# Feed-forward attention of a decoder: the norm ahead of the projections applied by ScalarE instead of VectorE

**Profile.** One profiled execution on the slowest core, in us unless ns is written; L12 is line 12 of the kernel. 1 busy time (PEld: TensorE's weight loads), 2 busy tenths in 40 slices (PEclk: granted clock), 3 DMA queues, 4 the chain that ended last, 5 costly groups with the idle time before them and its releaser, 6 DMA issues.

```text
span 1304.4 us, 30732 instructions
## 1 busy us (share of the span) xinstructions
PE 1212.0 (93%) x9953; PEld 981.6 (75%) x9953; DVE 926.4 (71%) x2791; ACT 804.6 (62%) x1629; POOL 711.3 (55%) x1279
## 2 busy tenths in 40 slices
PE   4999999999998798999999999999999999999996
PEld 3777777777776577777776799998777777768996
DVE  7799999988776878888986222125888888635553
ACT  5677777666664366666666555564666666664552
POOL 4555555664331157777778531432677775446553
PEclk9999999999999999999999999999999999999999
DMA  4887887425666455454452688797656565356763
GB/s 120 227 240 233 228 226 188 127 79 144 177 170 158 116 133 127 125 139 129 121 132 61 213 234 235 240 259 225 152 150 150 158 153 147 83 159 178 213 200 103
DMA packets 208579, 216.93 MB, mean 166 GB/s; under 512 B 46691, under 2 KB 157795, under 8 KB 208420
## 3 DMA queue, kind: packets, MB, share of 16 engines
q1 hardware_dynamic: 191088, 193.49, 55.0%
q0 software_dynamic: 6304, 14.43, 3.7%
q10 hardware_dynamic: 11028, 7.06, 1.7%
HBM read 126.90 MB, written 85.46 MB: 163 GB/s over the span
## 4 chain that ended last, share of the span: by engine, by line
PE 59%; DVE 14%; SPq 7%; issue 6%; DMA 5%; POOL 4%; ACT 4%; POOLq 0%; DVEq 0%; ACTq 0%
PE weights L1600 6%; PE scores L640 5%; PE weights L697 4%; PE values L736 4%; DVE negmax L1041 4%; SPq L479 4%; PE weights L702 3%; PE values L743 3%; PE scores L1584 3%; PE scores L1861 3%; DMA windows<-parts 3%; PE scores L649 3%; PE weights L1877 3%; PE tokens L672 2%; SPq L461 2%
## 5 line engine op out<-in xcount | busy, mean ns | idle before, releaser
L1197 POOL TENSOR_SCALAR_AFFINE_SELECT probs<-probs 128x256 f32<-128x256 f32 (+1 forms) x576 | 280.8, 493 | 219.5 <-ACT probs L886 216.3
L886 ACT ACTIVATE probs<-weights 128x512 f32<-128x512 f32 x448 | 264.6, 597 | 109.0 <-PE weights L697 85.7
L1041 DVE TENSOR_REDUCE negmax<-scores 128x4 f32<-128x512 f32 x384 | 260.9, 685 | 76.0 <-PE scores L640 62.6
L640 PE MATMUL scores<-keys,queries 128*128 128x512 f32 (+1 forms) x384 | 182.2, 477 | 4.3 <-issue 0.8
L886 ACT ACTIVATE probs<-weights,keybias 128x512 f32<-128x512 f32 x192 | 131.5, 688 | 62.4 <-PE weights L697 47.5
L697 PE MATMUL weights<-queries,keys 104*128 104x256 f32 x768 | 156.4, 286 | 1.1 <-issue 0.9
L697 PEld LDWEIGHTS weights<-queries,keys 104*128 104x128 f32 x768 | 137.8, 191 | 21.6 <-issue 3.5
L1045 DVE TENSOR_REDUCE negmax<-scores 128x2 f32<-128x512 f32 (+1 forms) x192 | 130.9, 686 | 24.9 <-PE scores L646 15.4
L702 PEld LDWEIGHTS weights<-queries,keys 104*128 104x128 f32 x768 | 112.4, 191 | 10.7 <-ACT probs L886 0.9
L702 PE MATMUL weights<-queries,keys 104*128 104x128 f32 x768 | 108.1, 264 | 0.5 <-ACT probs L886 0.5
L736 PE MATMUL values<-probs,v 128*32 128x256 f32 x1536 | 104.4, 390 | 2.7 <-POOL probs L1197 2.7
(11 more groups left out here) (289 smaller groups left out, 2720.5 us busy)
## 6 DMA issues: line engine op xcount, KB each, us to landing
windows<-parts SPq DMA_DIRECT2D x192, 192.0 KB
queries<-windows SPq DMA_DIRECT2D x64, 384.0 KB
hidden_room<-in_m_w SPq DMA_DIRECT2D x78, 256.0 KB, 3.1
out_room<-in_m_w SPq DMA_DIRECT2D x78, 256.0 KB, 3.2
keys<-windows SPq DMA_DIRECT2D x192, 96.0 KB
routed_rows<-zeros SPq DMA_DIRECT2D x64, 256.0 KB, 3.5
windows<-parts SPq DMA_DIRECT2D x64, 120.0 KB
expert_rows<-probs ACTq DMA_DIRECT2D x46, 128.0 KB
```

The lines of the kernel that those rows point to most:

```text
L640: i = pe.matmul(bank[:], queries[0:rows, s, t * P:(t + 1) * P], keys[0:rows, s::S4, half * P:(half + 1) * P], start=True, stop=True)
L886: act.activation(probs[:, n % RING], weight_banks[n % 2][:], ACT.Exp, scale=SCALE, **bias).then_inc(exp_done.sem, 1)
L1041: i = dve.tensor_reduce(most[:, part, s, :], bank[:].rearrange("p (a k) -> p a k", k=P), AX.X, ALU.max, negate=True)
L1197: pool.affine_select(out=block, in_=block, compare_op=ALU.is_ge, fill=0.0, base=0, pattern=[[0, heads], [1, P]], channel_multiplier=-1).th ...
```

**Starting point.**

| what | value |
|---|---|
| median of 3 runs | 1309.41 us (1305.33 to 1312.77) |
| the profiled execution | 1306.06 us |
| its span in the profile | 1304.4 us |
| TensorE matmul busy | 1212.0 us (93%) |
| VectorE busy | 926.4 us (71%) |
| ScalarE busy | 804.6 us (62%) |
| pool engine busy | 711.3 us (55%) |
| chain that ended last | PE 59%, DVE 14%, SPq 7%, issue 6%, DMA 5%, POOL 4%, ACT 4% |

**Computes.**

```python
def _ln(x, w, b):
    m = x.mean(-1, keepdims=True)
    v = x.var(-1, keepdims=True)
    return (x - m) / jnp.sqrt(v + 1e-05) * w + b

x = _layernorm(x + attention(x))                 # 16 heads of 8, causal
x = _layernorm(x + cross_attention(x, ctx))      # 16 heads of 8, 64 keys
y = x
for l in range(2):
    y = y + _attn(_ln(y, ln1_w[l], ln1_b[l]), ...)   # 16 heads of 8, causal
    h = _ln(y, ln2_w[l], ln2_b[l])
    y = y + moe(h, ...)          # l = 0: two experts of 8 per token; l = 1: two of 8 per sequence
x = _layernorm(x + y)
```

**Patch.** For items of the two feed-forward layers VectorE stops after the variance. The pool engine, after `rstd`, makes `shift = -mean * rstd` (two 128x1 operations), a slot after the power. ScalarE then writes `tok = Identity(rstd * x + shift)` in two activations, in slot -20 of an item (slot -21 from item 49 on), behind the exponential of that slot. VectorE's write of `tok` stood in slot -20, and TensorE's transposes stay in slot -19. Three waits that ordered things behind VectorE's write now point at ScalarE's, and three new ones guard the reuse of `meanvar`, `rstd` and `shift`, which have one buffer each.

```diff
+        shift = const("shift", [P, NT])
...
-        tok_by_dve, tok_by_pool = signal("tok_by_dve", {"self": 1, "ffn": 1}), signal("tok_by_pool", {"ctx": 1})
+        tok_by_dve, tok_by_pool, tok_by_act = (signal(f"tok_by_{n}", {kind: 1}) for n, kind in (("dve", "self"), ("pool", "ctx"), ("act", "ffn")))
+        shift_ready = signal("shift_ready", {"ffn": 1})
...
+        def act_prepare(act, g):
+            stats, meanvar, vareps, rstd = norms["pre"]
+            x = xin[g % LANES]
+            act.wait_ge(transposed.sem, transposed.at(g - 2))
+            act.wait_ge(shift_ready.sem, shift_ready.at(g))
+            for t in range(NT):
+                i = act.activation(tok[g % 2][:, t, :], x[:, t, :], ACT.Identity, bias=shift[:, t:t + 1], scale=rstd[:, t:t + 1])
+            i.then_inc(tok_by_act.sem, 1)
+            yield
...
         def act_stages(g):
+            if U.kind == "ffn":
+                route += ((AT.prepare + 3 - (g > 3 * B), 1, act_prepare),)
...
         def norm_begin(dve, which, g, z, eps, weight=None):
             dve.wait_ge(dve_step, stats_done)
+            if which == "pre" and g > 2 * B:
+                dve.wait_ge(shift_ready.sem, shift_ready.at(g - 1))
...
         def dve_prepare(dve, g):
             if U.kind == "ffn":
                 yield from norm_begin(dve, "pre", g, x, 1e-5)
+                return
...
-            if U.kind == "ffn":
-                i = norm_end(dve, "pre", g, x, tok[g % 2])
-            else:
-                dve.wait_ge(masks_ready.sem, masks_ready.at(g))
-                for t in range(NT):
-                    i = dve.tensor_scalar(tok[g % 2][:, t, :], x[:, t, :], keeps[:, seq, t:t + 1], None, ALU.mult)
+            dve.wait_ge(masks_ready.sem, masks_ready.at(g))
+            for t in range(NT):
+                i = dve.tensor_scalar(tok[g % 2][:, t, :], x[:, t, :], keeps[:, seq, t:t + 1], None, ALU.mult)
             i.then_inc(tok_by_dve.sem, 1)
...
         def pool_pre(pool, g):
+            stats, meanvar, vareps, rstd = norms["pre"]
+            if g > 2 * B:
+                pool.wait_ge(tok_by_act.sem, tok_by_act.at(g - 1))
             yield from pool_norm(pool, "pre", g)
+            pool.wait_ge(norm_rstd["pre"].sem, norm_rstd["pre"].at(g))
+            for t in range(NT):
+                i = pool.tensor_scalar(shift[:, t:t + 1], meanvar[:, t, 0:1], rstd[:, t:t + 1], -1.0, ALU.mult, ALU.mult)
+            i.then_inc(shift_ready.sem, 1)
```

More of the change, by code:

```diff
@@ L390, in tok_ready @@
         def tok_ready(g):
-            made = tok_by_pool if units[g].kind == "ctx" else tok_by_dve
+            made = {"self": tok_by_dve, "ctx": tok_by_pool, "ffn": tok_by_act}[units[g].kind]
             return made.sem, made.at(g)
@@ L1532, in pool_rows @@
                     if half == 0:
-                        pool.wait_ge(tok_by_dve.sem, tok_by_dve.at(last))
+                        pool.wait_ge(*tok_ready(last))
                     else:
@@ L1785, in sp_fetch @@
                 if q == 0:
-                    sp.wait_ge(tok_by_dve.sem, tok_by_dve.at(last))
+                    sp.wait_ge(*tok_ready(last))
                     for n in range(2):
@@ L1938, in dve_gate @@
                 dve.wait_ge(fetched.sem(q), fetched.at(q))
+                if q == 0:
+                    dve.wait_ge(*tok_ready(last))
                 norm_stats(dve, "pre", xin[lane])
```

**After the run.** The kernel now needs 0.57% more time.

The changed kernel takes 1315.56 us (median of 11 runs, 1310.38 to 1319.9) against 1308.11 us of the kernel before on the same chips (11 runs): ratio 1.0057, 95% interval 1.0037 to 1.0076. It is slower by about 7 us, where no clear change with a lean to faster was forecast. The profiled executions were 1306.06 us before and 1318.0 us after, so their spans (1304.4 and 1316.4 us) lie 12.0 us apart, where the medians lie 7.4 us apart.

The account below looks back on a forecast made before the run. The prediction took the first layer as held by TensorE's idle time for VectorE's tok, the second as having no idle time before the transposes to free. Sum: 1309.4 - 10 + 8 = 1307 us, range 1293 to 1320.

Parts of the forecast that it names:

- no clear change with a lean to faster: Whole kernel: 1307 us; chances faster by over 0.5% 0.39, within 0.5% 0.33, slower by over 0.5% 0.28.
- Layer 0: First feed-forward layer: TensorE's 0.90 us idle for VectorE's tok shrinks, 0.7 us an item off, about 14 items, -10 us.
- Layer 1, the wait: Second feed-forward layer: ScalarE's tok needs shift, which stands behind an indirect DMA ending at 1025.95 and comes about 1026.3.
- The path from it: Second feed-forward layer: tok ends about 1026.9, the next exponential near 1027.5; the following exponential, its mask and value matmuls slip.
- Layer 1, the size: Second feed-forward layer: 0.7 us an item added, for 11 items, +8 us.
- way to slower: Both layers: 0.3 us an item saved in the first, 1.2 lost in the second (-4 + 13), 1318 us; slower's chance 0.28.

**Why the prediction was wrong.**

**What the change cost, and why.** The kernel became 7.4 us slower (1315.56 against 1308.11 us) because in the second feed-forward layer, layer 1, the pool engine makes `shift` behind an indirect DMA of 1.01 us, and ScalarE, which applies the norm in order ahead of its next exponential, stands for it. With `shift` and that DMA changed in place and nothing else, the kernel took 1301.11 us, 14.4 us less. With the change in layer 0 alone it took 1297.22 us, against 1307.43 us of the kernel before beside it, so the part in layer 1 cost 18.3 us.

**Layer 0: right.** The prediction took 10 us off there, because TensorE stood 0.90 us an item for VectorE's `tok` while ScalarE was idle in that place. With layer 0 alone changed, 10.2 us came off (1307.43 to 1297.22 us). Between 440 and 640 us TensorE waited 8.3 us for `tok` in the kernel before, and no such wait is left in the changed kernel.

**Layer 1, the wait: right. The path from it: right in part.** The prediction read from the queue of the pool engine that `shift` would end near 1026.3 in an item whose transposes stood at 1026.76, and that ScalarE's in-order wait would hold an exponential and delay TensorE. In the changed kernel `shift` ends 1.02 us ahead of the transposes (1032.23 and 1033.25), ScalarE waits 1.66 us, and TensorE, which had no idle time there, waits 0.76 us. The Trainium skill, "PSUM — Partial Sum Buffer", section "Engine vs sequencer instructions", says that the queues of ScalarE, VectorE and GpSimd are strictly first in, first out. The trace agrees: no exponential passes the waiting piece. But the prediction had `tok` ready at 1026.9, 0.14 us behind the transposes' old place, and laid the delay on the exponential behind it, its mask and the value matmuls. With ScalarE's piece put one exponential later, only 0.38 us of the added 1.29 us an item came back, and TensorE still stood 0.81 us an item for `tok`. The late `tok` itself is the larger part.

**Layer 1, the size: the step that failed.** The term "0.7 us an item on, for 11 items: +8 us" measured 18.3 us (1315.56 less 1297.22). An item here is the distance between the transposes of one sequence and of the next. Three things were missing in the term:

- The period rose by 1.29 us an item (15.85 to 17.14 us, the mean of the ten from item 4 on), not by 0.7. With the step from item 3 to item 4 that makes 15.5 us for eleven items, between two profiled executions that lie further apart than the medians. The prediction had `tok` ready 0.95 us behind the end of the DMA (1025.95 to 1026.9); in the changed kernel it was 1.53 us (1031.67 to 1033.20). Most of that lies in ScalarE's piece. The prediction priced it by the copies of `v`, 0.45 us for two; it takes 0.88 us, 484 ns for each activation. The Trainium skill, "ScalarE: Activation LUTs", section "What ACT_TABLE_LOAD costs", gives 186 ns plus 0.833 ns an element plus about 93 ns for each per-partition scale or bias pointer, which makes 479 ns by estimate for 128 elements and two pointers, and the trace agrees. The delay also hits TensorE more than once: at the transposes (0.76 us), at the value matmuls behind (0.20 us), and at the maxima matmuls, whose waits for VectorE went from 1.4 to 3.4 us over 940 to 1100 us (nine times each). How the 1.29 us divide between these causes, no run shows. Putting ScalarE's piece behind the exponential gave back 0.38 us an item (16.76 us); making `shift` early gave back 0.9 us where it stood ahead of the mask and the DMA, and 1.1 us where it stood behind the mask and ahead of the DMA (16.21 and 16.03 us).
- Item 0 of the layer was left out. It is prepared among the routed experts, where TensorE had 0.75 us of idle time and now has 3.29 us, behind a wait of 2.52 us of ScalarE for `shift`. The stretch from the last transposes of layer 0 to its own grew by 2.8 us.
- The clock was left out. After that idle time the granted clock was 0.50 for 5.6 us, and the stretch from the transposes of item 0 to those of item 1 took 27.32 us instead of 24.41. The Trainium skill, "TensorE: Matmul & The Clock Gate", section "What's actually happening", describes an array clock that goes to half when the engine has been idle and back under work; the trace agrees with 0.50.

**The rival that came nearest.** The prediction's way to slower was 4 us saved in layer 0 and 13 us lost in layer 1. The sum was close (1318 us) and both terms were wrong: 10 saved and 18 lost.

**The added work itself.** The rival explanation is that ScalarE's 0.88 us of added work in each item cost the time, wherever `shift` stands. With `shift` ahead of the DMA and the same work on ScalarE, the period was 16.03 us, 0.18 us above the kernel before, and no piece of ScalarE's `tok` lay on the chain that ended last in layer 1. What held the value matmuls there, 0.42 us an item, was a mask in the pool engine's program, behind the 0.49 us of `shift` and the DMA. The same two activations put into the kernel before, on constants, cost 8.5 us, but there they went with a longer write of `tok` by VectorE, 2.01 us instead of 1.44, which TensorE waits for and the changed kernel does not have.

**What to carry to other kernels.**

When a piece of work moves to another engine, look at the new inputs that it waits for as well as at its own length; here they mattered more. Look where each of them stands in its maker's program, and count what lies ahead of it: here one DMA issue of 1.01 us, ahead of two operations of 0.50 us, turned 5.8 us of gain into 7.4 us of loss. Count the small operations that make such an input as work of their engine too. Price the new instruction by rows with the same operands, and sum each stage apart, with its first item, where an idle stretch can take the clock down.

**What the runs showed of the hardware.**

- An activation of 128x128 took 484 ns with a per-partition scale and bias, and the copies of `v`, of the same size but without them and from another input, took 275 ns.
- A wait of 3.29 us on TensorE cost about as much again behind it: 5.6 us at a granted clock of 0.50. With 2.62 us of idle time, in the kernel with ScalarE's piece a slot later, the granted clock was 0.55 in the mean of the 3.2 us behind it, and item 0 to item 1 of layer 1 took 26.07 us instead of 24.41. With 1.97 us of it, in the kernel with `shift` ahead of the DMA, the clock was 1.00 behind it, and the stretch took 24.41 us, as before.
- With two activations added on ScalarE, VectorE's instructions that share no data with them took longer: a pair of writes of `tok` went from 1.44 to 2.01 us, with the pool engine's DMA and masks in the same place beside it. Why is open.
- With the issue of an indirect DMA the pool engine of the changed kernel was busy for 0.94 to 1.13 us each time (64 times), and what stood behind it in its program waited.
